# A state-space prefix in half-tile units instead of whole channel tiles

**Profiler page.** One profiled execution on the slowest core, in us unless ns is written; L12 is line 12 of the kernel. 1 busy time (PEld: TensorE's weight loads), 2 busy tenths in 40 slices (PEclk: granted clock), 3 DMA queues, 4 the chain that ended last, 5 costly groups with the idle time before them and its releaser, 6 DMA issues. The chain is left out here.

```text
span 2970.4 us, 62543 instructions; the slowest of 8 cores (2890.0 to 2970.4 us)
## 1 busy us (share of the span) xinstructions
PE 1998.9 (67%) x22744; PEld 1289.3 (43%) x22744; DVE 2469.8 (83%) x2431; ACT 2238.8 (75%) x2859; POOL 2202.7 (74%) x1734
## 2 busy tenths in 40 slices
PE   1256677886998666666666666665667766677776
PEld 0123344443444355555555555553334433344443
DVE  7786689855888678888888888887999999889994
ACT  6986667642555489889988998887888888788882
POOL 6776678772567567876677667717999999898893
PEclk9987799999999767676667666667899899888888
DMA  6755668886333561000000010015211000522222
GB/s 205 233 181 194 210 215 296 260 250 214 140 144 138 173 161 29 25 26 24 35 20 21 20 39 20 20 36 129 84 32 35 27 27 25 112 70 71 79 81 93
DMA packets 175679, 311.39 MB, mean 105 GB/s; under 512 B 34741, under 2 KB 98698, under 8 KB 173450
## 3 DMA queue, kind: packets, MB, share of 16 engines
q1 hardware_dynamic: 175370, 307.28, 33.5%
HBM read 216.66 MB, written 90.58 MB: 103 GB/s over the span
## 5 line engine op out<-in xcount | busy, mean ns | idle before, releaser
L1854 DVE TENSOR_TENSOR_SCAN s_hb<-s_ab,h_sb,s_psu 128x896 f32<-128x896 f32 (+1 forms) x512 | 820.8, 1663 | 75.4 <-PE s_psu L1633 65.4
L1895 POOL TENSOR_TENSOR s_hcb<-s_hb,s_Crep 128x896 bf16<-128x896 f32 (+1 forms) x512 | 766.3, 1528 | 111.1 <-DVE s_hb L1854 99.0
L1385 DVE SCALAR_TENSOR_TENSOR pf_E<-pf_E,pf_psu 128x1344 f32<-128x1344 f32 x482 | 732.7, 1552 | 130.6 <-ACT pf_E L1294 85.8
L1294 ACT ACTIVATE pf_E<-pf_D,A_sb 128x1344 f32<-128x1344 f32 x482 | 661.2, 1425 | 71.3 <-DVE pf_E L1385 68.7
L1206 PE MATMUL pf_psu<-pf_Bd,pf_dxT 128*128 128x64 bf16 x10080 | 522.6, 223 | 281.4 <-DVE pf_E L1385 277.7
L1206 PEld LDWEIGHTS pf_psu<-pf_Bd,pf_dxT 128*128 128x128 bf16 x10080 | 470.8, 117 | 347.8 <-issue 345.5
L1816 ACT ACTIVATE s_ab<-s_dt,A_sb 128x896 f32<-128x896 f32 (+1 forms) x512 | 439.3, 871 | 36.4 <-DVE s_hb L1854 34.7
L1633 PE MATMUL s_psu<-s_Bd,s_dxT 128*128 128x64 bf16 x5632 | 275.5, 202 | 194.8 <-DVE s_hb L1854 177.1
L1633 PEld LDWEIGHTS s_psu<-s_Bd,s_dxT 128*128 128x128 bf16 x5632 | 235.8, 104 | 337.1 <-issue 316.5
L490 DVE SCALAR_TENSOR_TENSOR w_x<-w_big,w_x 128x1024 f32<-128x1024 f32 (+1 forms) x224 | 258.9, 1156 | 35.3 <-ACT w_big L723 31.1
L1643 PE MATMUL s_psy<-s_hcb,eye_sb 128*128 128x512 bf16 (+1 forms) x768 | 263.3, 408 | 29.6 <-POOL s_hcb L1895 28.2
(11 more groups left out here) (159 smaller groups left out, 3804.6 us busy)
## 6 DMA issues: line engine op xcount, KB each, us to landing
w_xl<-x_pre SPq DMA_DIRECT2D x42, 512.0 KB, 4.3
sxc<-c_xc SPq DMA_DIRECT2D x48, 448.0 KB, 2.8
pf_xct<-sxc SPq DMA_DIRECT2D x15, 1344.0 KB, 6.1
racc<-f_r SPq DMA_DIRECT2D x33, 512.0 KB, 5.8
w_x<-wg SPq DMA_DIRECT2D x22, 512.0 KB, 6.6
w_xl<-x_own SPq DMA_DIRECT2D x22, 512.0 KB, 4.6
w_x<-wu SPq DMA_DIRECT2D x22, 512.0 KB, 6.6
f_r<-racc SPq DMA_DIRECT2D x22, 512.0 KB, 7.7
```

The costliest lines, as they stand in the source:

```text
L1294: act.activation(out=Eb[k % 4][:], in_=Db[et % 2][:, t0:t0 + CW], func=AF.Exp, scale=A_sb[:, col:col + 1])._wait_ge(b_cs.sem, et + 1).then ...
L1385: v.scalar_tensor_tensor(Eb[k % 4][:], Eb[k % 4][:], 1.0, ps_u[k % 2][:, 0:CW], ALU.mult, ALU.mult, accum_out=acc[:, col, c:c + 1])._wait_ ...
L1854: v.tensor_tensor_scan(hb[k % 4][:, 0:width(w)], ab[k % 4][:, 0:width(w)], ps_u[k % 2][:, 0:width(w)], h0_sb[:, col:col + 1], ALU.mult, AL ...
L1895: pool.tensor_tensor(hcb[k % 4][:, 0:wd], hb[k % 4][:, 0:wd], Crep[:, n, 0:wd], ALU.mult)._wait_ge(s_h.sem, k + 1).then_inc(s_hc.up())
```

**Old kernel.**

| what | before |
|---|---|
| median of 3 runs (lowest to highest) | 3048.09 us (2976.53 to 3067.24) |
| the profiled execution | 2971.95 us |
| its span on the slowest core (core 3) | 2970.4 us |
| spans of all cores | 2890.0 to 2970.4 us |
| first and last step of the prefix on core 3 | 1043.4 and 1989.7 us |
| core 3, whole span: PE, DVE, ACT, POOL busy | 67%, 83%, 75%, 74% |

**Computes.**

```python
def _selective_scan(x, delta, Bm, Cm, A):
    h0 = zeros(batch, 2048, 16)
    def step(h, inp):
        xt, dt, bt, ct = inp
        h = exp(dt[..., None] * A) * h + (dt * xt)[..., None] * bt[:, None, :]
        return h, einsum('ben,bn->be', h, ct)
    ...
delta = softplus(x @ wd1.T @ wd2.T + wd2_b)
```

**Change tried.** Each channel tile becomes two units of 1344 tokens, the later half first, so 32 units of 15 steps (16 in the first two). D of the earlier half goes on from the first value of the later one. The two halves of one buffer of D, of turned products and of loaded x serve in turn as the buffers of consecutive units, and the two PSUM banks of scratch become one buffer of two banks. Growing and turning go in two parts per unit of 11 and 10 blocks of 64 tokens in place of six pieces per tile, and E has eight buffers. The loads of the second half of B and of x are issued earlier.

```diff
 
     def prefix_state(T, late):
         NB = T // 64
-        NCK = -(-T // 1536)
-        CW = T // NCK
-        G0, GE = NS * NCK, (NS - 1) * NCK
-        count = lambda et: GE if et else G0
-        base = lambda et: G0 + GE * (et - 1) if et else 0
-        pieces = [(t0, min(CH, T - t0)) for t0 in range(0, T, CH)]
-        P = len(pieces)
-        EX = P + 1
+        CW, HB = T // 2, T // 128
+        NW, NE = 2 * ET, 8
+        half = lambda w: 1 - w % 2
+        cols = lambda w: slice(half(w) * CW, (half(w) + 1) * CW)
+        count = lambda w: NS if w < 2 else NS - 1
+        base = lambda w: NS * w if w < 2 else 2 * NS + (NS - 1) * (w - 2)
+        parts = [(0, (HB + 1) // 2), ((HB + 1) // 2, HB)]
+        first_parts = [(0, 8), (8, HB)]
...
-        hl = sb("pf_hl", [128, NB, 2, 64], BF16)
-        dxT = [sb(f"pf_dxT{j}", [128, NB, 128], BF16) for j in range(2)]
-        Db = [sb(f"pf_D{j}", [128, T]) for j in range(2)]
-        Eb = [sb(f"pf_E{j}", [128, CW]) for j in range(4)]
-        acc = sb("pf_acc", [128, ET * NS, NCK])
+        hl = sb("pf_hl", [128, HB, 2, 64], BF16)
+        dxT = sb("pf_dxT", [128, NB, 128], BF16)
+        Db = sb("pf_D", [128, T])
+        Eb = [sb(f"pf_E{j}", [128, CW]) for j in range(NE)]
+        acc = sb("pf_acc", [128, ET * NS, 2])
         zero1 = sb("pf_zero", [128, 1])
         ps_u = [ps(f"pf_psu{j}", [128, 1536]) for j in range(2)]
-        ps_t = ps("pf_pst", [128, CH])
-        ps_k = ps("pf_psk", [128, CH])
-        onescol = ps_k[:, 0:1]
+        ps_t = ps("pf_pst", [128, 2 * CH])
+        onescol = ps_t[:, 2 * CH - 1:2 * CH]
...
-        ex_before = lambda et: 4 + EX * (et - 1) if et else 0
-        dx_before = lambda et: 4 + 3 * (et - 1) if et else 0
-        at = lambda s: s if s <= 12 else GE * s // 32
-        LV = 7
-        z_at = {at(i): i for i in range(P)}
-        ex_at = {at(i + 1): i for i in range(P)}
-        T_at = {at(s): i for i, s in enumerate((21, 23, 25, 27, 29, 30)[:P])}
-        Te_at = {g + 1: i for g, i in T_at.items()}
-
-        def step(et, g):
-
-            if et:
-                return g // NCK, g % NCK
-            return (g, 0) if g < NS else ((g + NS - 1) % NS, 1)
+        z_before = lambda w: 2 * w - 1 if w else 0
+        ex_before = lambda w: 3 * w - 1 if w else 0
+        dx_before = lambda w: 3 * w - 1 if w else 0
+        lv_before = lambda w: 11 * (w // 2 - 1) + 5 * (w % 2)
+        state = lambda w, g: (g + NS - 1) % NS if w == 1 else g
...
+                def turned(pe, w, i):
+                    if i == 0:
+                        pe.wait_ge(b_ex.sem, ex_before(w) + 2)
+                        pe.wait_ge(b_dx.sem, dx_before(w + 1))
+                        pe.wait_ge(b_cs.sem, w + 1)
+                    else:
+                        pe.wait_ge(b_Te.sem, 2 * w + 1)
+                    b0, b1 = parts[i]
+                    for b in range(b0, b1):
+                        mi = pe.transpose(pt[:, (b - b0) * 128:(b - b0 + 1) * 128],
+                                          hl[:, b, :, :].rearrange("p r t -> p (r t)"), eye_sb[:])
                     mi.then_inc(b_T.up())
 
-                def low_delta(pe, et, i):
-                    if i > 0:
-                        pe.wait_ge(b_ex.sem, ex_before(et) + i)
-                    elif et > 1:
-                        pe.wait_ge(b_Te.sem, P * et)
-                    t0, w = pieces[i]
-                    pe.matmul(ps_t[:, 0:w], wd2T_sb[:, et * 128:(et + 1) * 128], dlow_sb[:, t0:t0 + w],
-                              start=True, stop=True).then_inc(b_z.up())
-
-                def turned(pe, et, i):
-                    t0, w = pieces[i]
-                    pe.wait_ge(b_Te.sem, P * et + i)
-                    if i == 0:
-                        pe.wait_ge(b_ex.sem, ex_before(et) + P)
-                    pe.wait_ge(b_dx.sem, dx_before(et + 1))
-                    for b in range(w // 64):
-                        mi = pe.transpose(pt[:, b * 128:(b + 1) * 128],
-                                          hl[:, t0 // 64 + b, :, :].rearrange("p r t -> p (r t)"), eye_sb[:])
-                    mi.then_inc(b_T.up())
-
-                def make_u(pe, et, g):
-                    k, (n, c) = base(et) + g, step(et, g)
-                    t0 = c * CW
+                def make_u(pe, w, g):
+                    k, n = base(w) + g, state(w, g)
                     B5, n5 = (Bl, 0) if n == NS - 1 else (Bd, n)
                     if k >= 2:
                         pe.wait_ge(b_s.sem, k - 1)
-                    if et == 0:
-                        if c == 0:
-                            pe.wait_ge(b_bd[n // 4].sem, 64 if n < 12 else 128)
-                        elif g == NS:
-                            pe.wait_ge(b_be.sem, 320)
-                    if et == 0 and g in (0, NS):
-                        pe.wait_ge(b_Te.sem, HP if g == 0 else P)
-                    elif g == 0:
-                        pe.wait_ge(b_Te.sem, P * (et + 1))
-                    for b in range(CW // 64):
-                        tb = t0 // 64 + b
-                        mi = pe.matmul(ps_u[k % 2][:, b * 64:(b + 1) * 64], dxT[et % 2][:, tb, :],
+                    if w == 0:
+                        pe.wait_ge(b_bd[n // 4].sem, 64 if n < 12 else 128)
+                    elif w == 1 and g == 0:
+                        pe.wait_ge(b_be.sem, 320)
+                    if g == 0:
+                        pe.wait_ge(b_Te.sem, 2 * (w + 1))
+                    for b in range(HB):
+                        tb = half(w) * HB + b
+                        mi = pe.matmul(ps_u[k % 2][:, b * 64:(b + 1) * 64], dxT[:, tb, :],
                                        B5[:, n5, tb % 2, tb // 2, :], start=True, stop=True)
                     mi.then_inc(b_u.up())
 
                 first_delta(pe)
-                for i in range(HP):
+                for i in range(2):
                     first_turned(pe, i)
-                for et in range(ET):
-                    for g in range(count(et)):
-                        if et == 0 and 7 <= g < 7 + HP:
-                            first_turned(pe, HP + g - 7)
-                        if et + 1 < ET and g in z_at:
-                            low_delta(pe, et + 1, z_at[g])
-                        if et + 1 < ET and g in T_at:
-                            turned(pe, et + 1, T_at[g])
-                        make_u(pe, et, g)
+                for w in range(NW):
+                    for g in range(count(w)):
+                        if w + 1 < NW and g in (0, 2):
+                            low_delta(pe, w + 1, g // 2)
+                        if w + 1 < NW and g in (12, 13):
+                            turned(pe, w + 1, g - 12)
+                        make_u(pe, w, g)
...
+                def grow(act, w, i):
+                    if w >= 2 and i == 0:
+                        act.wait_ge(b_cs.sem, w)
+                        act.wait_ge(b_dx.sem, dx_before(w - 1))
+                    b0, b1 = parts[i]
+                    t0, wd, et = half(w) * CW + b0 * 64, (b1 - b0) * 64, w // 2
+                    act.activation(out=dtile[:, t0:t0 + wd], in_=ps_t[:, 0:wd], func=AF.Exp,
                                    bias=wd2b_sb[:, et:et + 1])._wait_ge(
-                                       b_z.sem, P * et + i + 1).then_inc(b_ex.up())
...
+                                       b_z.sem, z_before(w) + i + 1).then_inc(b_ex.up())
+
+                def delta(act, w):
+                    d = dtile[:, cols(w)]
+                    if w == 0:
+                        act.wait_ge(b_f.sem, 1)
+                    else:
+                        act.wait_ge(b_mn.sem, 2 * w)
+                    act.activation(out=d, in_=d, func=AF.Ln, bias=1.0).then_inc(b_ex.up())
+
...
+                def evict(act, w, i):
+                    if w >= 2 and i == 0:
+                        act.wait_ge(b_u.sem, base(w - 1))
+                    b0, b1 = parts[i] if w else first_parts[i]
+                    o = pt[:, 0:(b1 - b0) * 128] if w else ps_u[1][:].bitcast(BF16)[:, b0 * 128:b1 * 128]
+                    act.activation(out=dxT[:, half(w) * HB + b0:half(w) * HB + b1, :].rearrange("p a b -> p (a b)"),
+                                   in_=o, func=AF.Copy)._wait_ge(b_T.sem, 2 * w + i + 1).then_inc(b_Te.up())
+
+                def last_E(act, w):
+                    if w > 2:
+                        act.wait_ge(b_lv.sem, lv_before(w - 1) + 2)
+                    col = w // 2 * NS + NS - 1
+                    act.activation(out=lastE[:], in_=Db[:, cols(w)], func=AF.Exp,
+                                   scale=A_sb[:, col:col + 1])._wait_ge(b_cs.sem, w + 1).then_inc(b_le.up())
+
+                first_grow(act)
+                delta(act, 0)
+                for i in range(2):
+                    evict(act, 0, i)
+                for w in range(NW):
+                    for g in range(count(w)):
+                        if w >= 2 and g == 1:
+                            last_E(act, w)
```

(195 more changed lines are left out.)

133 lines of the change are left out of this document (21 added, 112 removed).

**Outcome.** New time over old: 0.9734, so faster.

The changed kernel takes 2896.93 us, the median of 6 runs (2890.35 to 3023.63), against 3012.31 us for 6 runs of the kernel before. The ratio is 0.9734 with a 95% interval of 0.9714 to 0.9754, so the change makes the kernel 2.7% faster.

The account below looks back on a forecast made before the run. VectorE and ScalarE, both near full, waiting for each other in the odd cores' prefix: 2970 less about 75 gives 2895 us, with the slowest even core at 2895.5 us as second limit. Predicted 2900 us, between 2885 and 2965.

Parts of the forecast that it names:

- Most of the 85.8 us go, by the ring of eight and the even halves: Odd cores' prefix: VectorE's 85.8 us wait for exponentials mostly goes, as eight buffers let ScalarE run ahead and halves spread preparation.
- The TensorE wait stays at 40 us: Odd cores' prefix: VectorE's 40 us wait for u stays, with ten or eleven transposes, 2.7 us, standing between two steps.
- Larger evictions save ScalarE a little, and the first step comes a few microseconds earlier: Odd cores' prefix: 64 evictions in place of 96 save ScalarE a little; later half first starts steps a few microseconds earlier.
- 75 us for the odd cores: Odd cores' whole span: the sum of the gains, 2970 us less about 75, so 2895 us.
- Even cores set a second limit at 2895.5 us: Slowest even core, without a prefix, ends at 2895.5 us and hides any larger gain of the odd cores.
- The way to the other side: Prefix: 2.7 us transposes and 1.0 us eviction exposed twice in 32 units add 237 us; kernel about 3078 us.

**Why the prediction was right.**

The prediction of 2900 us, in a range of 2885 to 2965 us, was right: the kernel takes 2896.93 us, a ratio of 0.9734 (0.9714 to 0.9754).

**The main cause of the measured outcome** is that VectorE no longer waits for ScalarE's exponentials in the odd cores' prefix: 85.8 us of waiting before, 0.2 us after, on core 3. The busy time of both engines hardly moved (VectorE 823.09 to 817.41 us, ScalarE 834.11 to 825.59 us), while the prefix from first to last step went from 946.3 to 856.1 us. What ended the wait is a lead: ScalarE reaches the evictions at about the time TensorE has turned (it waits 13.3 us there in place of 38.1), with enough exponentials made beforehand that VectorE goes on meanwhile. The ring alone didn't do it, and neither did ring and units together in another order. Eight buffers put into the kernel before left the time as it was (ratio 0.9986), since ScalarE made twelve exponentials in a row and then stood 6.43 us at an eviction whose transposes weren't there. The changed kernel with six buffers in place of eight lost 65 of the 90 us, and with eight buffers but its two evictions right behind their transposes it was slower than the kernel before, odd cores at 3072 us against 2970 us. Half units with the four buffers of before were run only with these early evictions (odd cores at 3125 to 3136 us), in an order that does not suit them, so what the units do by themselves is not shown.

**Most of the 85.8 us go, by the ring of eight and the even halves.** Right in size, 85.6 us went. Loose in the cause: the step named the ring and the evenness and left out the order. The change also moves the evictions behind the first two exponentials of their own unit, and with eight buffers and only these two put back the prefix took 1054.2 us on core 5, 198 us more.

**The TensorE wait stays at 40 us.** Right, 44.5 us; 8.7 us of that, and 5.2 us of the 40.0, lie before the first step, so within the prefix it went from 34.8 to 35.8 us. The reason given was too dark: ten or eleven transposes were counted at 256 ns each, 2.7 us together, but that is the mean duration of one, and they overlap. Ten in a row took 0.72 us in one unit of the changed kernel and 1.09 us in another, and the row that the 256 ns came from has 630 of them in 63.9 us of busy time, 0.10 us each.

**Larger evictions save ScalarE a little, and the first step comes a few microseconds earlier.** Both true and small: the evictions took 82.2 us in place of 86.5 us of ScalarE's time, 64 in place of 96, and the first step came at 1041.5 in place of 1043.4 us.

**75 us for the odd cores.** Core 3 gained 94.1 us: 90.2 in the prefix, 1.9 before it and the rest, 2.0, behind it. The term was 19 us too small. From before the first to behind the last step VectorE's idle time fell by 84 us (125.9 to 41.6 us) and its busy time by 6 us, which the prediction did not count: steps now follow each other without a gap (1.48 us from start to start, while each lasts 1.55 us), so the products overlap more and their busy time went from 732.7 to 724.2 us.

**Even cores set a second limit at 2895.5 us.** Right, and it is what made the forecast hit although the odd cores' term was too small: the slowest core of the profile is an even one at 2895.2 us, with the odd ones at 2876.3 to 2881.6 us. Had the odd cores alone set the time, at 2881.6 us, it would have lain under the range's lower end of 2885 us.

**The way to the other side**, transposes and evictions exposed at each unit, 237 us, did not come about with eight buffers. Its price was also too high, as it took the same 2.7 us for the transposes. The mechanism is real, though: with six buffers TensorE waited 70.1 us for evictions in the prefix (21.8 us with eight) and VectorE 107.9 us for TensorE. The Trainium skill ("Perfetto Trace Analysis", Identifying Performance Opportunities, under Optimization Strategy) says that the same gap coming back in a stretch can mean too few buffers. The runs agree for the half units (six buffers against eight, 65 us), and not for the kernel before, where eight buffers in place of four gave 0.1%.

What stays open: in whole tiles with eight buffers and ScalarE's preparation four steps later the prefix took 961.3 us, and 899.2 us once its exponentials of the last state were moved too, so about half of the gain needs no halves. Whether the other half does was not settled, nor what in the halves brings it: scans of 3.01 us in place of 5.81 us, two evictions in a row in place of six, or the even spread.

**What to carry to other kernels.**

When two engines that are each 86 to 91% busy wait for each other in turn, look at what each instruction in the order of the faster one waits for next before adding buffers: a deeper ring helps only up to the next instruction in that order which waits for somebody else. Place the instructions that serve the next unit some steps behind their producers, and make the ring deep enough for that distance and for the consumer's longest other instruction (here a scan of two steps' length, over which six buffers were too few). And look at the cores that don't run the changed stage, because the slowest of them caps what can be won.

**What was not expected of the hardware.**

The granted clock of TensorE in the prefix rose with the change from 0.67 to 0.74 of 2.4 GHz; it does the same matmuls in less time. In the slowest of the kernels, with four buffers and early evictions, it was 0.61. In the changed kernel the 21 matmuls of a step took 0.77 us in some steps and 1.28 us in others:

```profile
1332.30 0.77 PE L1194 MATMUL pf_psu<-pf_Bd,pf_dxT 128*128 128x64 bf16 x21 [0.70 <-DVE pf_E L1362]
1336.68 1.28 PE L1194 MATMUL pf_psu<-pf_Bd,pf_dxT 128*128 128x64 bf16 x21 [3.61 <-DVE pf_E L1362]
1338.16 1.28 PE L1194 MATMUL pf_psu<-pf_Bd,pf_dxT 128*128 128x64 bf16 x21 [0.20 <-DVE pf_E L1362]
...
1341.25 0.77 PE L1194 MATMUL pf_psu<-pf_Bd,pf_dxT 128*128 128x64 bf16 x21 [0.45 <-DVE pf_E L1362]
```

The granted clock in the first two of these steps, as windows of core 3:

```profile
1332.30:1333.07 0.77, 0.77 (x21) 0.65 (x21) 0.77 (x1) 0.77 (x2) 0.77 (x1) 1.00 0.00 0
1336.68:1337.96 1.28, 1.28 (x21) 1.12 (x21) 1.28 (x2) 1.28 (x2) 1.20 (x2) 0.50 0.06 13
```

The fast step ran at 1.00, the level of 2.4 GHz, the slow one at 0.50, the level of 1.2 GHz. Here the slow steps follow the 3.61 us in which VectorE scanned and TensorE stood still, and some steps later they are fast again. Not every slow step has such a stand before it: one at 1304.13 us took 1.28 us at 0.50 ahead of the scan, after steps with at most 0.70 us of idle time before each since 1296.76 us. Either duration fits into the 1.48 us of a product, so it cost little here.
